# Cross attention and a quantised feed-forward on one core: every engine's calls written out in another order

## The chip, the cores and the metric

The kernel runs on one core of a Trainium2 chip, in one launch. The metric is the device time in microseconds (us) of that launch, as the median of the runs of a kernel. The engines are PE (TensorE, matrix products and transposes into PSUM), DVE (VectorE), ACT (ScalarE), POOL (GpSimd) and SP, which here only issues DMAs. Each engine works through its own list of instructions in order; a wait on a semaphore holds up all that stands behind it on that engine.

## What is computed

For 16 sequences of 56 tokens with 256 channels, each with its context of 64 channels:

```python
x = x + xattn(layernorm(x), ctx, Wq, Wkv, Wout)      # 16 heads of 16 channels, causal mask
x = x + ffn(layernorm(x), w_gate, w_up, w_down)

def xattn(q, ctx, Wq, Wkv, Wout):
    qp = q @ Wq.T ; k, v = split(ctx @ Wkv.T)
    scores = einsum('bhqd,bhkd->bhqk', qh, kh) / 4   # masked to k <= q: keys beyond 56 are never seen
    return (softmax(scores) @ vh) @ Wout.T

def qlinear(x, w):                                   # ternary weights, activations in 8 bits per token
    wq = clip(round(w / ws), -1, 1), ws = mean|w| + eps
    xq = clip(round(x / xs), -128, 127), xs = max|x| / 127 + eps
    return (xq @ wq.T) * xs * ws

ffn(y) = qlinear(silu(qlinear(y, w_gate)) * qlinear(y, w_up), w_down)      # 256 -> 1024 -> 256
```

## The kernel before

The 896 tokens are worked on in two tilings. Attention goes by eight **pairs** u = 0..7 of two sequences (112 tokens); the projections, the norms and the feed-forward go by seven **tiles** t = 0..6 of 128 tokens.

For a pair, PE writes the scores of all heads into four PSUM banks `sc` (`scores`, L1077); DVE takes the maxima (`score_maxima`, L806) and subtracts them (`subtract_maxima`, L813), which frees `sc` for the next pair; PE transposes the result (`transpose_scores`, job "tr"); ACT takes the exponentials into `pT` (L428); PE multiplies them with V (`products_with_v`, job "pv"); DVE divides by the sums (`divide_by_sums`, L825); PE transposes the attention (job "aT"), ACT reads it.

For a tile, PE projects with Wout (job "op"), DVE adds the residual (L847) and takes the statistics (L859); POOL makes the factors (`moments_to_factors` L502 and L504, `power` L509) and normalises into `y_sb` (L515); DVE takes the largest magnitude of each token (`token_maxima`, L871), its scale (L878) and the reciprocal (L885); POOL rounds (`round_tokens`, L578) and multiplies the scales (`gate_up_scales`, L561); PE transposes the codes (job "xqT"), ACT reads them. Then, in two halves c = 0, 1 of 512 columns: PE writes gate and up into the four banks `sc` (`gate_up`, L1142), ACT takes the SiLU of the gate (L692), DVE multiplies it with up into `h_sb` (`gate_times_up`, L902). After both halves DVE takes the largest magnitude (`gated_maxima`, L909), its scale (L916) and the reciprocal (L923); POOL, ACT or, for the last half of all, DVE rounds (`round_gated`, L350 and L638); PE transposes the codes (job "ht"), ACT reads them into `hT`, PE multiplies with the down weights (job "dn"), and ACT with POOL (L714, L599) or DVE alone (L942) makes the output, which SP sends out.

The weights of gate, up and down become ternary on the way: sums of magnitudes on ACT, their mean through PE (job "mean"), rounding on POOL (`round_weights`, L587, six pieces), signs on ACT (`ternary_signs`, L674, six pieces), then a transposing DMA for each of the three matrices (L452).

What sets the order: the loop over **slots** `for s in range(SLOTS)`, written once for each engine, calls the functions with s, and tables such as `OP_SLOTS`, `AMAX_SLOTS`, `ROUND_SLOTS`, `SIGN_SLOTS` and `MISC_JOBS` say what is done in which slot. Gate and up begin in slot 8, after all eight scores. Four PSUM banks `bank0` to `bank3` are shared by all other products in turn: job number n of `misc_no` takes bank n mod 4, and waits until job n - 4 has been read.

Of the kernel before, what the change touches and what calls it, by code (L numbers as in the profile page):

```python
# [17 lines left out]
NT_SLOT0 = 8  # L18
GU0 = NT_SLOT0
HT0 = GU0 + 2  # L20
DN0 = HT0 + 1
OP_SLOTS = [3, 4, 5, 6, 7, 9, 10]
AMAX_SLOTS = [4, 5, 6, 7, 8, 10, 11]
XQ_SLOTS = [6, 6, 8, 9, 10, 12, 13]
LN1_SLOTS = {-1: [1, 2, 3, 4, 5], 0: [6], 1: [], 2: [], 3: []}
ABS_SLOTS = {(0, 'scalar'): [0], (1, 'scalar'): [1], (3, 'scalar'): [2]}
MEAN_SLOTS = [1, 4, 4]
ROUND_SLOTS = [2, 2, 4, 4, 5, 6]
SIGN_SLOTS = [3, 3, 6, 6, 6, 7]
WARM_PRODUCTS = 6  # L30
WARM_MORE = {('wkvT', 0): 1}

# [6 lines left out]
MISC_JOBS = {-1: [('wkvT', 0), ('ctxT', 0), ('wqT', 0), ('k', 0, (0, 1), (0, 1)), ('xT', 0), ('ctxT', 1), ('wkvT', 1), ('q', 0, 1),  # L44
      ('k', 1, (0, 4), (1,)), ('k', 0, (1, 4), (1,))],
 0: [('xT', 1), ('k', 1, (0, 4), (0,)), ('k', 0, (1, 4), (0,)), ('q', 1, 2), ('v', 0), ('v', 2), ('xT', 3), ('xT', 2)],
 1: [('q', 2, 4), ('xT', 5)],
 2: [('v', 1), ('v', 3)],
 3: [('xT', 4), ('woT', 0), ('xT', 6), ('q', 4, 6)],
 4: [],  # L50
 5: [('q', 6, 8)]}

VECTOR_READS = [('k', 0, (0, 1), (0, 1)), ('v', 2), ('xT', 4), ('xT', 2), ('xT', 6), ('q', 4, 6), ('woT', 0), ('wkvT', 0), ('ctxT', 1),
 ('xT', 5), ('q', 1, 2)]

SUM_TILES = [5, 6]
AT_BEHIND = [3, 5, 8]
SUB_BEHIND = {0: 0, 1: 0, 2: 10, 3: 3}

WIDE = [('k', 0, K_FIRST, (0, 1)), ('k', 0, K_REST, (0,)), ('k', 0, K_REST, (1,))]
KEY_GROUPS = [[], [(0, 2), (2, 4)]]
WIDENINGS = {0: [], 1: [(1, 1, 1), (1, 1, 0)], 2: [(1, 0, 0), (1, 0, 1)], 3: [], 4: [], 5: []}

ROUNDER = [('gpsimd', 'gpsimd'), ('scalar', 'gpsimd'), ('scalar', 'scalar'), ('gpsimd', 'gpsimd'), ('gpsimd', 'gpsimd'),
 ('gpsimd', 'gpsimd'), ('scalar', 'vector')]

# [4 lines left out]

def xattn_ffn(nc, x, ctx_512, wq, wkv, wout, w_gate, w_up, w_down, out):
# [40 lines left out]
    assert [t for s in sorted(LN1_SLOTS) for t in LN1_SLOTS[s]] == list(range(DV, NT)) and max(LN1_SLOTS) <= OP_SLOTS[0]
    K_JOBS = [job for s in sorted(MISC_JOBS) for job in MISC_JOBS[s] if job[0] == "k"]
    Q_JOBS = [job for s in sorted(MISC_JOBS) for job in MISC_JOBS[s] if job[0] == "q"]


    misc = {s: list(MISC_JOBS.get(s, [])) for s in range(-1, SLOTS)}  # L160
    for w in range(3):
        if w < 2:
            misc[MEAN_SLOTS[w]] += [("mean", w)]
    for t in range(NT):
        misc[XQ_SLOTS[t]] += [("xqT", t)]

# [4 lines left out]
    misc_no = {job: n for n, job in enumerate(misc[-1])}  # L171
    for s in range(SLOTS):
        at_jobs = [("aT", s - 2)] if 0 <= s - 2 < NP - 1 else []
        tr_jobs = [("tr", s - 1, 0), ("tr", s - 1, 1)] if 0 <= s - 1 < NP else []
        op_jobs = [("op", OP_AT[s])] if s in OP_AT else []
        pv_jobs = [("pv", s - 1)] if 0 <= s - 1 < NP else []
        ht_jobs = ht_halves(s - HT0) if 0 <= s - HT0 < NT else []
        dn_jobs = [("dn", s - DN0)] if 0 <= s - DN0 < NT else []
        at_last = [("aT", NP - 1)] if s == NP else []
# [1091 lines left out]
```

## Time and profile before

| | us |
|---|---|
| median of 3 runs | 86.26 (86.23 to 86.41) |
| span of the profiled execution, first to last instruction | 84.4 |
| what lies around the span, by the median | 1.86 |
| PE busy | 77.3 |
| DVE busy | 66.8 |
| ACT busy | 57.1 |
| POOL busy | 47.2 |

No time of the profiled execution itself is listed beside its span, so 86.26 - 84.4 = 1.86 us is taken as what lies around it. In the rows below, a row of a timeline has the start, the duration, the engine, the line of the kernel, the operation with output and inputs, and the count of instructions that are drawn together; in square brackets stands the idle time of the engine before it and what ended that. The distance from one start to the next is what an instruction costs its engine; the duration runs until its result is written.

### The profile page before, as it was taken

What the parts mean: (1) busy time and instruction counts of PE and PEld (TensorE: products, weight loads), DVE (VectorE), ACT (ScalarE), POOL (GpSimd) and SP (SyncE); (2) the same over time, 40 slices, a digit from 0 to 9 for tenths busy, and PEclk for the clock granted to TensorE, in tenths of its full rate; (3) what the DMA queues carried; (4) which work ended last, traced back from release to release, by engine and by line L of the source; (5) the groups of instructions that cost most, each with busy time, mean ns of one, the idle gap of its engine ahead of it and who ended that gap; (6) DMA issues with size and microseconds to landing.
All of it is one profiled execution on the core that took longest, in us unless ns stands there. A gap on an engine that the chain in (4) does not pass through costs nothing.

```text
span 84.4 us, 2742 instructions
## 1 busy us (share of the span) xinstructions
PE 77.3 (92%) x1035; PEld 56.4 (67%) x1035; DVE 66.8 (79%) x160; ACT 57.1 (68%) x101; POOL 47.2 (56%) x117
## 2 busy tenths in 40 slices
PE   5999999999999999999999998999968899998840
PEld 2367748798889878788787787575535565765530
DVE  3564986996847988997799993589999999999740
ACT  0615376999879984234079978947469999985630
POOL 5650488789992006379584846303887309668030
PEclk9999999999999999999999999999999999999997
DMA  1876899970000049400000297600000000110233
GB/s 15 235 241 238 190 378 353 380 309 25 0 8 0 4 82 83 91 0 12 0 0 8 59 189 143 113 0 0 0 0 0 0 0 0 62 41 29 66 124 124
DMA packets 11748, 7.60 MB, mean 90 GB/s; under 512 B 6552, under 2 KB 11480, under 8 KB 11736
## 3 DMA queue, kind: packets, MB, share of 16 engines
q1 hardware_dynamic: 11068, 6.93, 31.5%
q10 hardware_dynamic: 668, 0.51, 1.9%
q8 instruction: 8, 0.13, 0.7%
q14 instruction: 4, 0.03, 0.1%
HBM read 4.95 MB, written 0.92 MB: 69 GB/s over the span
## 4 chain that ended last, share of the span: by engine, by line
PE 68%; DVE 12%; issue 5%; DMA 4%; ACT 3%; POOL 3%; ACTq 1%; POOLq 0%; DVEq 0%
PE bank L985 36%; PE sc L985 14%; PE bank L1115 9%; DVE amax L909 4%; DMA ctx_sb<-in_ctx_dram 4%; DVE h_sb L902 4%; PE bank L1139 3%; PE bank L1052 2%; ACT hT L638 2%; PE bank L1200 2%; POOL wf_sb L350 2%; PE bank L1044 1%; DVE amax L871 1%; ACT wf_sb L692 1%; DVE stats L856 1%
## 5 line engine op out<-in xcount | busy, mean ns | idle before, releaser
L985 PE MATMUL sc<-wT,xqT 128*128 128x512 bf16 x56 | 13.7, 380 | 1.3 <-DVE h_sb L902 1.3
L692 ACT ACTIVATE wf_sb<-sc,s_out 128x512 f32<-128x512 f32 x14 | 9.4, 707 | 3.1 <-PE sc L985 1.9
L350 POOL TENSOR_SCALAR wf_sb<-h_sb,r_tok 128x512 f32<-128x512 f32 x9 | 6.2, 696 | 8.5 <-DVE r_tok L923 8.3
L902 DVE SCALAR_TENSOR_TENSOR h_sb<-sc,s_out,wf_sb 128x512 f32<-128x512 f32 x14 | 9.9, 745 | 1.1 <-ACT wf_sb L692 1.1
L428 ACT ACTIVATE pT<-bank 128x448 f32<-128x448 f32 x16 | 7.9, 546 | 4.2 <-PE bank L1115 3.9
L985 PEld LDWEIGHTS bank<-v_wide,pT 128*64 128x64 f32 x256 | 8.2, 138 | 2.4 <-issue 2.3
L985 PEld LDWEIGHTS sc<-wT,xqT 128*128 128x128 bf16 x56 | 5.1, 98 | 6.9 <-DVE h_sb L902 2.4
L810 DVE TENSOR_REDUCE mx<-sc 128x16 f32<-128x896 f32 x8 | 8.7, 1088 | 1.2 <-PE sc L985 1.2
L985 PE MATMUL bank<-v_wide,pT 128*64 128x34 f32 x256 | 9.0, 225 | 0.4 <-issue 0.3
L502 POOL TENSOR_SCALAR veps<-mv 128x1 f32<-128x1 f32 x13 | 2.5, 192 | 11.4 <-DVE mv L865 7.6
L819 DVE TENSOR_TENSOR shifted<-sc,mx 128x896 f32<-128x896 f32 x8 | 8.7, 1086 | 0.1
L909 DVE TENSOR_REDUCE amax<-h_sb 128x1 f32<-128x1024 f32 x7 | 8.5, 1220 | 0.2
L1115 PE MATMUL bank<-ident,shifted 128*128 128x128 f32 x64 | 8.5, 276 | 0.0
L985 PE MATMUL bank<-wdT,hT 128*128 128x256 bf16 x56 | 7.2, 272 | 0.9 <-ACT hT L638 0.9
L638 ACT ACTIVATE hT<-bank 128x1024 bf16<-128x1024 f16 (+1 forms) x7 | 6.8, 972 | 1.8 <-PE bank L1200 1.7
L985 PE MATMUL bank<-woT,attnT 128*128 128x256 f32 x28 | 7.4, 387 | 0.2
L985 PE MATMUL bank<-xnT,wqT 128*128 128x224 f32 (+1 forms) x40 | 7.4, 328 | 0.1
L1115 PEld LDWEIGHTS bank<-ident,shifted 128*128 128x128 f32 x64 | 7.0, 141 | 0.5 <-issue 0.2
L509 POOL TENSOR_TENSOR rstd<-veps,minus_half 128x1 f32<-128x1 f32 x13 | 7.2, 550 | 0.0
L985 PEld LDWEIGHTS bank<-xnT,wqT 128*128 128x128 f32 x40 | 6.2, 190 | 1.0 <-ACT k_wide L391 0.6
L587 POOL TENSOR_SCALAR wf_sb<-wf_sb,w_inv 128x1024 f32<-128x1024 f32 x6 | 6.7, 1122 | 0.0
L674 ACT ACTIVATE tern<-wf_sb,minus_magic 128x1024 bf16<-128x1024 f32 x6 | 6.6, 1153 | 0.1
(115 smaller groups left out, 158.1 us busy)
## 6 DMA issues: line engine op xcount, KB each, us to landing
wf_sb<-in_L_ffn_w_gate_dram SPq DMA_DIRECT2D x1, 1024.0 KB, 5.6
wf_sb<-in_L_ffn_w_up_dram SPq DMA_DIRECT2D x1, 1024.0 KB, 9.5
wf_sb<-in_L_ffn_w_down_dram SPq DMA_DIRECT2D x1, 1024.0 KB, 11.5
out_dram<-k_wide SPq DMA_DIRECT2D x7, 128.0 KB, 1.8
x_sb<-in_x_dram SPq DMA_DIRECT2D x1, 512.0 KB, 4.8
wq_sb<-in_L_xattn_Wq_dram ACTq DMA_DIRECT2D x1, 256.0 KB, 3.6
x_sb<-in_x_dram SPq DMA_DIRECT2D x1, 256.0 KB, 3.9
wo_sb<-in_L_xattn_Wout_dram SPq DMA_DIRECT2D x1, 256.0 KB, 6.0
```

The lines of the kernel that those rows point to most:

```text
L350: ops.tensor_scalar(h_int[:, t % 2, c, :], h_sb[:, t % 3, GC * c:GC * c + GC], r_tok[:, 1, t:t + 1], CODED, ALU.mult, ALU.add).then_inc(hi ...
L428: last = nc.scalar.activation(pT[:, i % 2, n0:n0 + 4 * 2 * S].rearrange("p (m b q) -> p m b q", m=4, b=2), bank[:, :].rearrange("p (m b q) ...
L509: nc.gpsimd.tensor_tensor(rstd[:, i:i + 1], veps[:, i:i + 1], minus_half[:, 0:1], ALU.pow).then_inc(rstd_ready, 1)
L587: nc.gpsimd.tensor_scalar(piece, piece, w_inv[:, w:w + 1], MAGIC, ALU.mult, ALU.add).then_inc(w_int_ready, 1)
L638: return nc.scalar.activation(dst, src, ACT.Copy, scale=scale, bias=bias)
L692: nc.scalar.activation(g_sb[:, t % 2, GC * c:GC * c + GC], SC[:, j % 4, :], ACT.Silu, scale=s_out[:, 0, t:t + 1]).then_inc(silu_ready, 1)
L810: nc.vector.tensor_reduce(mx[:, u % R, :].rearrange("p (g h) -> p g h", g=NG4), scores_of(), axis=AX_X, op=ALU.max).then_inc(max_ready, 1)
L819: nc.vector.tensor_tensor(shifted[:, u % R, :, 0:S].rearrange("p (g h) k -> p g h k", g=NG4), scores_of(), mx[:, u % R, :].rearrange("p (g ...
L902: nc.vector.scalar_tensor_tensor(h_sb[:, t % 3, cols], SC[:, j % 4, :], s_out[:, 1, t:t + 1], g_sb[:, t % 2, cols], ALU.mult, ALU.mult).th ...
L909: nc.vector.tensor_reduce(amax[:, 1, t:t + 1], h_sb[:, t % 3, :], axis=AX_X, op=ALU.max, apply_absolute_value=True).then_inc(h_amax_ready, 1)
L985: return nc.tensor.matmul(*a, **k)
L1115: last = nc.tensor.transpose(bank[:, P * m:P * m + P], shifted[:, u % R, h0:h0 + 2, :].rearrange("p h k -> p (h k)"), ident[:, :])
```

## The change

The slots and their tables go. Each engine's calls are written out one by one, `scores(7)`, `job('xqT', 0)`, `transpose_attention(5)` and so on, and the list `JOBS` gives each PSUM job its number, in the order in which PE now calls them. The instructions are the same ones: each engine has as many as before (681 issued on PE, 162 on DVE, 104 on ACT, 121 on POOL, 21 on SP, without the hardware's own passes). Helper functions for a product on POOL (`multiply_gated`, `copy_up`) are added and never called, since every entry of `PRODUCER` is "vector". The waits are for the same data; where a wait counted slots it now counts calls.

```diff
-    misc_no = {job: n for n, job in enumerate(misc[-1])}
...
+    misc_no = {job: n for n, job in enumerate(JOBS)}
...
-            for s in range(NT_SLOT0, SLOTS):
...
-                transpose_scores(s)
...
-                misc_products(s)
-                output_projection(s)
-                products_with_v(s)
-                gate_up(s, 0)
...
+            output_projection(4)
+            transpose_scores(7)
+            gate_up(0, 0)
+            products_with_v(6)
+            products_with_v(7)
+            gate_up(0, 1)
...
```

**PE, end of the attention.** `shifted` are the scores of a pair on their way to the exponentials, `pT` the exponentials, `attnT` the attention, `y_int` the codes of a tile, `sc<-wT,xqT` gate and up. Before, from the scores of the last pair on:

```order
L985 MATMUL sc<-k_wide,qT 64x112 x16
L1139 MATMUL bank<-ident,attn 128x128 x2
L1115 MATMUL bank<-ident,shifted 128x128 x8
L985 MATMUL bank<-woT,attnT 128x256 x2
L985 MATMUL bank<-v_wide,pT 64x34 x16
L1115 MATMUL bank<-ident,shifted 128x128 x8
L1139 MATMUL bank<-ident,attn 128x128 x2
L1073 MATMUL bank<-ident_h,y_int 128x128 x2
L985 MATMUL bank<-v_wide,pT 64x34 x16
L985 MATMUL sc<-wT,xqT 128x512 x4
```

Now, from the same place:

```order
L1049 MATMUL sc<-k_wide,qT 64x112 x16
L1137 MATMUL bank<-ident_h,y_int 128x128 x2
L1194 MATMUL bank<-ident,attn 128x128 x2
L1173 MATMUL bank<-ident,shifted 128x128 x8
L1137 MATMUL bank<-ident_h,y_int 128x128 x2
L1049 MATMUL bank<-woT,attnT 128x256 x2
L1173 MATMUL bank<-ident,shifted 128x128 x8
L1049 MATMUL sc<-wT,xqT 128x512 x4
L1049 MATMUL bank<-v_wide,pT 64x34 x32
L1049 MATMUL sc<-wT,xqT 128x512 x8
```

The products with V of pair 6 stood ahead of the last transposes of scores and now stand behind them, behind the first half of gate and up, together with those of pair 7; the codes of tiles 0 and 1 are transposed after the scores of pair 7 instead of in the two slots before.

**DVE, around the maxima of the last pair** (`mx<-sc`, `shifted<-sc,mx`). Before:

```order
L834 TENSOR_TENSOR attn<-bank,rden 128x256
L810 TENSOR_REDUCE mx<-sc 128x16
L871 TENSOR_REDUCE amax<-y_sb 128x1
L819 TENSOR_TENSOR shifted<-sc,mx 128x16x56
L878 TENSOR_SCALAR s_tok<-amax 128x1
```

Now, from the subtraction of pair 6 on:

```order
L819 TENSOR_TENSOR shifted<-sc,mx 128x16x56
L840 TENSOR_TENSOR x_sb<-bank,x_sb 128x256
L858 TENSOR_REDUCE amax<-y_sb 128x1
L850 BN_STATS stats<-x_sb 128x6
L863 TENSOR_SCALAR s_tok<-amax 128x1
L829 RECIPROCAL rden<-bank 128x16
L833 TENSOR_TENSOR attn<-bank,rden 128x256
L868 RECIPROCAL r_tok<-s_tok 128x1
L854 BN_AGGR mv<-stats 128x2
L812 TENSOR_REDUCE mx<-sc 128x16
```

The token maximum of tile 2 stands three calls behind the subtraction of pair 6 and ahead of the maxima of pair 7; before, the token maximum in that slot was one of tile 3 and stood between maxima and subtraction.

**POOL, ahead of that token maximum**: the second norm of tile 1 and of tile 2 (each a `veps`, `negm`, `rstd`, `y_sb`). Before, from the normalised tile 1 to the normalised tile 2:

```order
L515 TENSOR_SCALAR y_sb<-x_sb,negm,rstd 128x256
L587 TENSOR_SCALAR wf_sb<-wf_sb,w_inv 128x1024 x2
L578 TENSOR_SCALAR y_int<-y_sb,r_tok 128x256
L561 TENSOR_TENSOR s_out<-w_scale,s_tok 128x2
L502 TENSOR_SCALAR veps<-mv 128x1
L504 TENSOR_SCALAR negm<-mv 128x1
L509 TENSOR_TENSOR rstd<-veps,minus_half 128x1
L515 TENSOR_SCALAR y_sb<-x_sb,negm,rstd 128x256
```

Now, between the same two:

```order
L439 TENSOR_SCALAR y_sb<-x_sb,negm,rstd 128x256
L490 TENSOR_SCALAR wf_sb<-wf_sb,w_inv 128x1024 x2
L426 TENSOR_SCALAR veps<-mv 128x1
L428 TENSOR_SCALAR negm<-mv 128x1
L448 MEMSET ident_h 128x128
L388 AFFINE_SELECT ident_h<-ident_h 128x128
L490 TENSOR_SCALAR wf_sb<-wf_sb,w_inv 128x1024
L483 TENSOR_SCALAR y_int<-y_sb,r_tok 128x256
L433 TENSOR_TENSOR rstd<-veps,minus_half 128x1
L470 TENSOR_TENSOR s_out<-w_scale,s_tok 128x2
L439 TENSOR_SCALAR y_sb<-x_sb,negm,rstd 128x256
```

A third piece of weights and the identity `ident_h`, which was built in the lead-in, have come in between the normalised tile 1 (first row) and the normalised tile 2 (last row); the rounding is that of the same tile.

**DVE, the gated tiles.** Before, for each tile:

```order
L902 SCALAR_TENSOR_TENSOR h_sb<-sc,s_out,wf_sb 128x512 x2
L909 TENSOR_REDUCE amax<-h_sb 128x1
L916 TENSOR_SCALAR s_tok<-amax 128x1
L923 RECIPROCAL r_tok<-s_tok 128x1
L902 SCALAR_TENSOR_TENSOR h_sb<-sc,s_out,wf_sb 128x512 x2
```

Now, from the products of tile 4 to those of tile 5:

```order
L888 TENSOR_REDUCE amax<-h_sb 128x1
L881 SCALAR_TENSOR_TENSOR h_sb<-sc,s_out,wf_sb 128x512
L893 TENSOR_SCALAR s_tok<-amax 128x1
L881 SCALAR_TENSOR_TENSOR h_sb<-sc,s_out,wf_sb 128x512
L898 RECIPROCAL r_tok<-s_tok 128x1
L888 TENSOR_REDUCE amax<-h_sb 128x1
L881 SCALAR_TENSOR_TENSOR h_sb<-sc,s_out,wf_sb 128x512
```

The first product of the next tile is put between the maximum of a tile and its scale, the second between the scale and its reciprocal.

## Rows read from the trace of the kernel before

**Rows 1.** The page's first line: span and number of instructions.

```profile
span 84.4 us, 2742 instructions
```

**Rows 2.** Stretches: length, then busy us of PE, PEld, DVE, ACT, POOL, clock, DMA.

```profile
15.35:51.40 36.05, 35.53 (x648) 29.70 (x648) 30.81 (x68) 26.01 (x46) 22.94 (x47) 1.00 0.31 68
...
56.67:78.57 21.90, 20.00 (x150) 12.39 (x147) 21.07 (x43) 17.78 (x29) 13.47 (x31) 1.00 0.04 13
```

**Rows 3.** Timeline of DVE, one gated tile and the start of the next.

```profile
69.52 1.41 DVE L902 SCALAR_TENSOR_TENSOR h_sb<-sc,s_out,wf_sb 128x512 f32<-128x512 f32 x2
70.96 1.22 DVE L909 TENSOR_REDUCE amax<-h_sb 128x1 f32<-128x1024 f32 x1
72.22 0.15 DVE L916 TENSOR_SCALAR s_tok<-amax 128x1 f32<-128x1 f32 x1
...
72.52 1.41 DVE L902 SCALAR_TENSOR_TENSOR h_sb<-sc,s_out,wf_sb 128x512 f32<-128x512 f32 x2
```

**Rows 4.** Timeline of DVE: first one product alone, then both of tile 1.

```profile
58.74 0.73 DVE L902 SCALAR_TENSOR_TENSOR h_sb<-sc,s_out,wf_sb 128x512 f32<-128x512 f32 x1
...
58.74 1.39 DVE L902 SCALAR_TENSOR_TENSOR h_sb<-sc,s_out,wf_sb 128x512 f32<-128x512 f32 x2
```

**Rows 5.** Timeline of POOL: second norm of tile 1, weights, rounding; identity in the lead-in.

```profile
5.87 0.30 POOL L464 TENSOR_SCALAR_AFFINE_SELECT ident_h<-ident_h 128x128 f16<-128x128 f16 x1
...
36.19 0.19 POOL L502 TENSOR_SCALAR veps<-mv 128x1 f32<-128x1 f32 x1 [0.35 <-DVE mv L865]
...
36.61 0.56 POOL L509 TENSOR_TENSOR rstd<-veps,minus_half 128x1 f32<-128x1 f32 x1
37.36 0.56 POOL L515 TENSOR_SCALAR y_sb<-x_sb,negm,rstd 128x256 f32<-128x256 f32 x1 [0.19 <-POOL rstd L509]
37.89 2.22 POOL L587 TENSOR_SCALAR wf_sb<-wf_sb,w_inv 128x1024 f32<-128x1024 f32 x2
40.09 0.48 POOL L578 TENSOR_SCALAR y_int<-y_sb,r_tok 128x256 f32<-128x256 f32 x1
```

**Rows 6.** Timeline of DVE: maxima and subtraction of the last pair.

```profile
46.91 1.09 DVE L810 TENSOR_REDUCE mx<-sc 128x16 f32<-128x896 f32 x1 [0.21 <-PE sc L985]
...
48.24 1.08 DVE L819 TENSOR_TENSOR shifted<-sc,mx 128x896 f32<-128x896 f32 x1
```

**Rows 7.** Timeline of PE: products with V of pair 6, last transposes of scores.

```profile
49.30 1.13 PE L985 MATMUL bank<-v_wide,pT 128*64 128x34 f32 x32
50.36 1.09 PE L1115 MATMUL bank<-ident,shifted 128*128 128x128 f32 x8
```

**Rows 8.** Timeline of ACT: a piece of signs, last exponentials, table, first SiLU.

```profile
48.98 1.15 ACT L674 ACTIVATE tern<-wf_sb,minus_magic 128x1024 bf16<-128x1024 f32 x1
51.05 0.98 ACT L428 ACTIVATE pT<-bank 128x448 f32<-128x448 f32 x2 [0.92 <-PE bank L1115]
52.05 1.28 ACT L628 ACT_TABLE_LOAD   x1
...
53.96 0.69 ACT L692 ACTIVATE wf_sb<-sc,s_out 128x512 f32<-128x512 f32 x1
```

**Rows 9.** Timeline of DVE: first gated maximum, last reciprocal of a gated tile.

```profile
56.67 1.22 DVE L909 TENSOR_REDUCE amax<-h_sb 128x1 f32<-128x1024 f32 x1
...
78.40 0.17 DVE L923 RECIPROCAL r_tok<-s_tok 128x1 f32<-128x1 f32 x1
```

**Rows 10.** Stretch of ACT alone: length, busy us, clock, DMA.

```profile
56.67:62.70 6.03, 3.30 (x6) 1.00 0.00 0
```

**Rows 11.** Timelines of ACT and DVE after the last gated reciprocal.

```profile
77.52 1.02 ACT L638 ACTIVATE hT<-bank 128x1024 bf16<-128x1024 f16 x1 [1.01 <-PE bank L1200]
78.60 0.72 ACT L638 ACTIVATE wf_sb<-h_sb,r_tok 128x512 f32<-128x512 f32 x1
...
81.80 0.48 DVE L942 SCALAR_TENSOR_TENSOR k_wide<-bank,s_out,x_sb 128x256 f32<-128x256 f32 x1 [1.16 <-PE bank L985]
```

**Rows 12.** DMA issues: output and input, queue, count, median us to landing.

```profile
wdT<-tern SPq DMA_TRANSPOSE x1, 4.5
```

More of the change, by code:

```diff
@@ L727, in _, with read @@
[L727 to L742 removed]
+            def read(*job):
+                read_misc(act, copy, job)
@@ new lines, in _ @@
+            read('v', 1)
+            read('v', 3)
+            ternary_signs(0)
+            read('tr', 2, 0)
+            read('aT', 1)
+            read('tr', 2, 1)
+            sum_magnitudes(2)
+            ternary_signs(1)
+            read('aT', 2)
+            read('tr', 3, 0)
+            read('tr', 3, 1)
+            read('aT', 3)
+            read('tr', 4, 0)
+            read('mean', 1)
+            read('tr', 4, 1)
+            read('q', 6, 8)
+            ternary_signs(2)
+            ternary_signs(3)
@@ new lines, in _ @@
+            read('aT', 4)
+            read('tr', 5, 0)
+            read('tr', 5, 1)
+            read('xqT', 0)
+            read('aT', 5)
+            read('tr', 6, 0)
+            read('tr', 6, 1)
+            read('xqT', 1)
+            read('tr', 7, 0)
+            read('tr', 7, 1)
+            table(ACT.Silu)
+            silu_gate(0, 0)
+            ternary_signs(4)
+            silu_gate(0, 1)
+            read('aT', 6)
+            silu_gate(1, 0)
+            silu_gate(1, 1)
+            read('aT', 7)
@@ new lines, in job, with output_projection @@
+            def job(*of):
+                write_misc(of)
+            def output_projection(t):
+                need = (P * (t + 1) - 1) // (2 * S)
+                pe.wait_ge(x_in[x_part(t)], 16)
+                bank = take_bank(("op", t))
+                wait_read(pe, ("woT", 0), *[("aT", u) for u in range(need + 1)])
+                whole = t in SUM_TILES
+                if whole:
+                    mm(bank[:, 0:C], ident[:, :], x_sb[:, t, :], start=True, stop=False)
+                for a in range(HALVES):
+                    last = mm(bank[:, 0:C], attnT[:, a, P * t:P * t + P], woT[:, a, :],
+                              start=(a == 0 and not whole), stop=(a == HALVES - 1))
+                last.then_inc(misc_written, 1)
@@ new lines, in down_projection @@
+            def down_projection(t):
+                bank = take_bank(("dn", t))
+                if t == 0:
+                    pe.wait_ge(wt_in[2], 16)
+                for c in range(NC8):
+                    if c % HC == 0 and c // HC < len(ht_halves(t)):
+                        wait_read(pe, ht_halves(t)[c // HC])
+                    last = mm(bank[:, 0:C], hT[:, t % 2, c, :], wdT[:, :, c, :],
+                              start=(c == 0), stop=(c == NC8 - 1))
+                last.then_inc(misc_written, 1)
@@ new lines, in _ @@
+            job('q', 1, 2)
+            job('xT', 3)
+            job('xT', 2)
+            scores(1)
+            transpose_scores(0)
+            job('q', 2, 4)
+            job('xT', 5)
+            job('mean', 0)
+            products_with_v(0)
+            scores(2)
+            transpose_attention(0)
+            job('xT', 4)
+            transpose_scores(1)
+            job('woT', 0)
+            job('v', 1)
+            products_with_v(1)
+            scores(3)
+            transpose_scores(2)
```

1168 lines of the change are left out of this document (625 added, 543 removed), and 11 rows, old and new, of the table JOBS.

## The prediction, made before the changed kernel was run

> **What bounds the kernel now.** I read the page first, then the chain of waits in order of time, then the timelines engine by engine, and last the stretches that they suggest. The profiled span is 84.4 us [rows 1]; the median of the runs is 86.26, so 1.86 us lie around the span, and I make the sum against the span and add them back. The reader should see two stages with two bounds. Up to about 51 us PE is never idle for long: 35.53 of 36.05 us between the second scores and the last transposes of scores [rows 2], with DVE, ACT and POOL below nine tenths. From the first gated maximum to the last gated reciprocal, 56.67 to 78.57 [rows 9], DVE is busy 21.07 of 21.90 us [rows 2] and the chain runs through it: products, maximum, scale, reciprocal, and on to the next tile's products. A gated tile costs 69.52 to 72.52 = 3.00 us there [rows 3]. The tail of 84.4 - 78.57 = 5.83 us then turns the last tile into output. So the time is set by when the DVE run begins, how long it is, and the tail. I follow the changed order by hand through these three, with the durations and start-to-start distances of the rows and 0.1 us for a signal between engines (my estimate: half of the 0.21 that DVE sat idle on PE's scores in [rows 6]).
>
> **Up to the last scores: nothing.** No instruction is added or removed, so PE's sum stays. In the lead-in POOL does more at once (three norms and a widening ahead of tile 3's), which I estimate to leave PE 0.5 us short once near 15 us; it is made good at the first product with V, which waits for exponentials in either order. The codes of tiles 0 and 1 move behind the scores of pair 7, which brings these some 0.3 us forward. I take 0, with 0.4 us to either side.
>
> **A new wait ahead of the maxima of pair 7.** On DVE the token maximum of tile 2 now stands ahead of them, and it needs `y_sb` of tile 2 from POOL. POOL's run up to there, from tile 0's moments at about 36.15 on (they stand behind the division of pair 3): two norms of 1.75 each, as 36.19 to 37.36 + 0.56 shows for one; two pieces of weights, 2.22; 0.42 for the factors of tile 2 (36.19 to 36.61); the identity, 0.7 by its select of 0.30 and a memset with a link between (an estimate, 0.5 to 0.8); a third piece, 1.1; rounding 0.48; power 0.55 and a small scale product of about 0.2; normalising 0.55 [rows 5]. Sum: 9.7, so `y_sb` is there at 45.9. DVE then does that maximum, tile 2's statistics, a scale, the division of pair 5 and two small ones, 1.6 in all, and reaches the maxima of pair 7 at 47.6, where before it was 46.91. From there to the subtraction is now 1.13, since the token maximum that made it 1.33 [rows 6] is gone: it starts at 48.73 and ends at 49.8, against 49.32. Behind that subtraction waits PE, for about 1 us in all.
>
> **What the moved products with V give.** Before, the last transposes of scores began at 50.36, behind the products of pair 6 which began at 49.30 [rows 7]. With those behind them they wait for the subtraction alone: 49.95, 0.4 earlier. Exponentials then end at 51.55 instead of 52.03, the table load follows, and the first SiLU, which came 1.91 behind the start of the load because two reads stood in front of it [rows 8], comes 1.4 behind it: 53.0 instead of 53.96. Gate and up of the first half are written by 51.8, so the step that gives the change its name hides fully, and the SiLU gains 1.0.
>
> **What DVE makes of it: nothing.** The first product waits on DVE behind tile 3's token maximum, whose `y_sb` has to go statistics (after the projection, 50.05) - factors - power - normalising, each on POOL: 52.8. Scale, division of pair 6 and reciprocal bring the product to 54.1. The second product stands behind tile 4's token maximum; POOL holds its norm behind a rounding that waits for that reciprocal, so it comes at 55.5, and the product at 55.9. One piece of signs (1.15, [rows 8]) now stands ahead of the second SiLU, but ends by 54.7. The first gated maximum: 55.93 + 0.75 + 0.04 = 56.7, before 56.67. Term: 0.0.
>
> **The DVE run: -1.65.** Two products without a wait between them cost 1.39, where one takes 0.73 [rows 4]: the second starts 0.66 after the first, some 0.08 before the first has written. A call that needs the one before it starts 0.04 after that has written: 70.96 + 1.22 to 72.22 [rows 3]. The new order puts a call of the next tile between every two that depend: maximum to product 1.14, product to scale 0.65, scale to product 0.08, product to reciprocal 0.65, reciprocal to next maximum 0.13, together 2.65 instead of 3.00. Six tiles: -2.1. The small calls of tiles 4 to 6 of the norms are spread in the same way: -0.35. Against that DVE waits for `y_sb` of tiles 5 and 6 in two new places, 0.2 and 0.6 by POOL's chains: +0.8. ACT has to deliver two SiLUs per 2.65 us; by my count it does so with 0.1 to 0.5 us to spare. Last reciprocal: 56.7 + 20.25 = 76.95, before 78.57.
>
> *A rule that speaks against this.* In the Trainium skill, VectorE: DVE Perf Modes, section "The DRAIN you can't avoid", says that after each operation the next does not start until the pipe is empty, and that leaving out semaphores between operations saves nothing. By that rule the interleaving would give 0 instead of -2.1. The pair in [rows 4] disagrees: its second product starts before the first is written.
>
> **The tail: +0.6.** ACT now has the last rounding (0.72) ahead of the read of tile 5's codes (1.02, [rows 11]), which before was over by 78.54; PE puts the transposes of tile 6 ahead of tile 5's product and does both last products behind that read. Rounding 76.97 to 77.7, read to 78.6, products 78.65 to 80.4, output on DVE 80.5 to 81.0, where it began at 81.80 [rows 11]; tile 5's output, which goes ACT and then POOL, is ready at about the same time, so that the two last DMAs queue at SP. End at 83.3 to 83.5. From the last reciprocal that is 6.45 instead of 5.83.
>
> **Covers.** The second transposing DMA starts at 43.1 and has to land by 50.9; at the 4.5 us of the third [rows 12] 3 us are left. The third starts at 59.3 instead of 50.1, lands at 63.8, and is needed at 67.8. If either cover went, PE would wait the excess, in full.
>
> **Sum.** 0.0 + 0.0 - 1.65 + 0.6 = -1.05: a span of 83.35, and 85.2 us with the 1.86.
>
> **The rivals.** *A. The chains overlap as little as before* (slower): a tile stays at 3.00 on DVE. Then the two waits for `y_sb` (0.8, less what slower products hide, so 0.2 to 0.8) and the tail remain: 84.4 + 0.8 to 1.4, or 87.1 to 87.7. It decides where a tile saves less than about 0.2 us, a sixth of what waits and tail add. [Rows 4] speak against it; that they show only products speaks for it. Chance 0.10. By the section of the Trainium skill named above, VectorE: DVE Perf Modes, this is the case that would hold.
>
> *B. POOL is later with tile 2* (slower): every us that `y_sb` comes after 45.9 goes to the subtraction of pair 7, the exponentials, and the run. From 1.05 us on the kernel is slower. One more piece of weights in the way is 1.1, and the lead-in or the mean of the last two weights could start POOL's run late by as much: 86.3 to 87.2, middle 86.8. For it: ten us of POOL without a gap, which no row of before has. Against: POOL's durations hardly vary. Chance 0.14.
>
> *C. ACT holds the run.* The change then doesn't do what it says: the products stand early, but their SiLUs are late. Two pieces of signs, 2.3 us, have come into the stretch in which ACT was idle 6.03 - 3.30 = 2.7 us [rows 8, 10], so the cover just holds; if half a us per three tiles is lost, the run gives -0.7 instead of -1.65: 86.15. Chance 0.18, for 85.9 to 86.4.
>
> *D. The waits for `y_sb` don't arise* (tiles 2, 3, 5, 6; my POOL chains are too long): up to 1.0 before pair 7 and 0.8 in the run come back, 83.5 to 84.6. Chance 0.13.
>
> **How the numbers follow.** My forecast, 84.6 to 85.9 with 85.2 as its time, has 0.45. A measurement can tell about 0.2%, or 0.17 us, from no change. Faster by more: the forecast, D, and half of C, 0.67. Within: 0.09, the rest of C. Slower: A and B, 0.24. The range for 8 in 10 takes the forecast, C, most of D and B: 84.0 to 87.0.
>
> **What would show it.** In the profile after: DVE idle for about 1 us, released by POOL's `y_sb`, ahead of the maxima of pair 7, and PE idle behind it; these missing is D, longer is B. The first SiLU 1 us earlier, but the first gated maximum within 0.3 us of 56.7. Gated maxima 2.65 us apart (A: 3.0; C: more than 2.65 with DVE idle and released by ACT's SiLU). From the last reciprocal to the end 6.4 us. Wrong I am if the second stage begins much later than 56.7, above all by way of a wait on PE before 45 us that I have not seen.

## The result, and the profile of the changed kernel

The changed kernel takes 85.61 us (median; 85.0 to 85.74) against 86.26 (86.23 to 86.67) of the kernel before beside it: a ratio of 0.9891, with a 95% interval of 0.985 to 0.9933. The forecast was 85.2 us, in a range of 84.0 to 87.0. The profiled execution took 85.69 us, with a span of 83.9. The medians count every execution and the ratios leave out the few that are over 1.5% longer than the fastest of the same kernel, which moves no median of this document by more than 0.07 us.

The page of the changed kernel: span, busy time of the engines, and the chain that ended last by engine.

```profile
span 83.9 us, 2741 instructions
...
PE 76.9 (92%) x1035; PEld 56.8 (68%) x1035; DVE 63.4 (76%) x160; ACT 57.4 (68%) x101; POOL 47.3 (56%) x117
...
PE 38%; POOL 20%; DVE 19%; issue 12%; ACT 4%; DMA 4%; POOLq 0%; DVEq 0%
```

The work is the same, but POOL has come into the chain with 20%: some 3 us of it lie in the lead-in (what comes ahead of the first scores), and most of the rest is POOL's work up to `y_sb` of tiles 2, 5 and 6, for which DVE waits, below. The stretches that answer to [rows 2], from the first gated maximum to the end of the last gated reciprocal, and from there to the end; columns as there.

```profile
56.95:77.14 20.19, 19.39 (x143) 12.58 (x144) 19.32 (x46) 18.33 (x32) 13.60 (x32) 1.00 0.16 33
77.14:83.90 6.76, 3.57 (x38) 2.88 (x36) 2.36 (x5) 2.59 (x4) 2.45 (x5) 1.00 0.35 118
```

The DVE run is 20.19 us long, where it was 21.90; the tail 6.76, where it was 5.83. The timeline of DVE shows how the run begins, what a tile costs in it and where it ends (answers to [rows 3, 6, 9]).

```profile
46.28 0.42 DVE L858 TENSOR_REDUCE amax<-y_sb 128x1 f32<-128x256 f32 x1 [0.88 <-POOL y_sb L439]
...
47.77 1.06 DVE L812 TENSOR_REDUCE mx<-sc 128x16 f32<-128x896 f32 x1
...
48.87 1.09 DVE L819 TENSOR_TENSOR shifted<-sc,mx 128x896 f32<-128x896 f32 x1
...
53.21 0.42 DVE L858 TENSOR_REDUCE amax<-y_sb 128x1 f32<-128x256 f32 x1 [1.66 <-POOL y_sb L439]
...
54.43 0.73 DVE L881 SCALAR_TENSOR_TENSOR h_sb<-sc,s_out,wf_sb 128x512 f32<-128x512 f32 x1
...
56.95 1.22 DVE L888 TENSOR_REDUCE amax<-h_sb 128x1 f32<-128x1024 f32 x1
...
61.90 0.42 DVE L858 TENSOR_REDUCE amax<-y_sb 128x1 f32<-128x256 f32 x1 [0.25 <-POOL y_sb L439]
...
66.29 0.42 DVE L858 TENSOR_REDUCE amax<-y_sb 128x1 f32<-128x256 f32 x1 [0.55 <-POOL y_sb L439]
...
72.90 1.22 DVE L888 TENSOR_REDUCE amax<-h_sb 128x1 f32<-128x1024 f32 x1
74.03 0.74 DVE L881 SCALAR_TENSOR_TENSOR h_sb<-sc,s_out,wf_sb 128x512 f32<-128x512 f32 x1
74.69 0.14 DVE L893 TENSOR_SCALAR s_tok<-amax 128x1 f32<-128x1 f32 x1
74.75 0.74 DVE L881 SCALAR_TENSOR_TENSOR h_sb<-sc,s_out,wf_sb 128x512 f32<-128x512 f32 x1
75.41 0.15 DVE L898 RECIPROCAL r_tok<-s_tok 128x1 f32<-128x1 f32 x1
75.53 1.22 DVE L888 TENSOR_REDUCE amax<-h_sb 128x1 f32<-128x1024 f32 x1
...
76.97 0.17 DVE L898 RECIPROCAL r_tok<-s_tok 128x1 f32<-128x1 f32 x1
```

There are four waits for `y_sb`, of tiles 2, 3, 5 and 6, and from one gated maximum to the next a tile now costs 72.90 to 75.53 = 2.63 us. The timelines of PE and ACT (answers to [rows 7, 8, 11]), first PE:

```profile
47.85 0.41 PE L1194 MATMUL bank<-ident,attn 128*128 128x128 f32 x2 [0.78 <-DVE attn L833]
...
50.25 1.04 PE L1173 MATMUL bank<-ident,shifted 128*128 128x128 f32 x8
...
78.95 1.91 PE L1049 MATMUL bank<-wdT,hT 128*128 128x256 bf16 x16
```

```profile
50.88 0.98 ACT L352 ACTIVATE pT<-bank 128x448 f32<-128x448 f32 x2 [0.89 <-PE bank L1173]
51.88 1.28 ACT L599 ACT_TABLE_LOAD   x1
...
53.29 0.67 ACT L640 ACTIVATE wf_sb<-sc,s_out 128x512 f32<-128x512 f32 x1
...
77.17 0.72 ACT L609 ACTIVATE wf_sb<-h_sb,r_tok 128x512 f32<-128x512 f32 x1
77.80 1.49 ACT L609 ACTIVATE hT<-bank 128x1024 bf16<-128x1024 f16 x2
```

PE stands still for 0.78 us behind DVE's division of pair 5, which comes late because DVE itself waited; at the end it makes both last products, sixteen matmuls, behind ACT's read of tile 5's codes, which stands behind a rounding. The seven output DMAs at SP (count, shortest, median and longest ns of an issue, first and last start):

```profile
L379 SPq DMA_DIRECT2D out_dram<-k_wide x7: 332/379/532, 73.9 to 81.7; - x7
...
DMA to landing us min/median/max: 1.7/1.8/2.2
```

DVE has written the last output at 80.89 + 0.48 = 81.37, and its DMA goes out at 81.7, behind that of tile 5.

### The profile page after: what moved, and what is told of

It is laid out like the page before. It is cut to its first block, busy times and chain, and to the rows that moved or that the text cites. A ratio compares the mean times of both kernels' runs of the same rounds, so it can differ in the third digit from the quotient of the medians.

```text
span 83.9 us, 2741 instructions
## 1 busy us (share of the span) xinstructions
PE 76.9 (92%) x1035; PEld 56.8 (68%) x1035; DVE 63.4 (76%) x160; ACT 57.4 (68%) x101; POOL 47.3 (56%) x117
## 4 chain that ended last, share of the span: by engine, by line
PE 38%; POOL 20%; DVE 19%; issue 12%; ACT 4%; DMA 4%; POOLq 0%; DVEq 0%
PE bank L1049 22%; PE sc L1049 7%; DVE h_sb L881 6%; PE bank L1173 5%; POOL wf_sb L490 4%; POOL rstd L433 4%; DMA wkv_sb<-_L_xattn_Wkv_expand_dram 4%; POOL y_sb L439 3%; DVE amax L888 3%; POOL wf_sb L274 2%; POOL veps L426 2%; DVE attn L833 2%; PE bank L1116 2%; PE bank L1194 2%; POOL negm L428 1%
## 5 line engine op out<-in xcount | busy, mean ns | idle before, releaser
L1049 PE MATMUL sc<-wT,xqT 128*128 128x512 bf16 x56 | 14.2, 380 | 0.7 <-DVE h_sb L881 0.6
```

Source lines behind the costliest of these rows:

```text
L1049: return nc.tensor.matmul(*a, **k)
```

## The experiments

Kernels made from the changed one are named by their edit. For each, three times are read off that bound the terms of the prediction: the first gated maximum, the end of the last gated reciprocal, and the tail from there to the end of the span. The third column tells when PE began the first scores, which no edit was meant to move.

| kernel | median, us | first scores | first gated max | last reciprocal ends | tail |
|---|---|---|---|---|---|
| before | 86.26 | 10.77 | 56.67 | 78.57 | 5.83 |
| changed | 85.61 | 11.26 | 56.95 | 77.14 | 6.76 |
| changed, once more | 85.23 | 10.76 | 56.39 | 76.55 | 6.75 |
| plain DVE run | 86.42 | 11.12 | 56.73 | 77.97 | 6.83 |
| before, DVE woven | 92.01 | 11.64 | 57.53 | 83.97 | 7.03 |
| before, DVE and POOL woven | 87.22 | 10.95 | 56.85 | 78.59 | 7.01 |
| gate and up moved back | 85.65 | 11.16 | 56.95 | 77.13 | 6.77 |
| tile 2 earlier on POOL | 84.20 | 10.85 | 55.53 | 75.69 | 6.81 |
| four tiles earlier on POOL | 83.79 | 10.76 | 55.00 | 75.23 | 6.77 |
| changed, output 5 on DVE | 84.77 | 10.83 | 56.47 | 76.62 | 6.38 |
| changed, rounding on POOL | 85.17 | 10.98 | 56.61 | 76.77 | 6.63 |
| all three | 83.69 | 10.85 | 55.07 | 75.30 | 6.70 |
| without the rounding | 83.62 | 10.88 | 55.11 | 75.34 | 6.36 |
| all three, two queues | 83.62 | 10.73 | 54.95 | 75.18 | 6.32 |

### The changed kernel once more

No edit.

> The changed kernel once more, unedited. In its profiled run, and in the two experiments timed first beside it, the first scores stood at 11.1 to 11.3 us; in all later experiments, whose lead-in is the same code, at 10.7 to 11.0. Theory (the lead-in takes either time from execution to execution, whatever the code): the first scores stand at 10.7 to 11.0 in this profile, or the times again fall into two groups about 0.4 us apart (85.0 to 85.3 and 85.6 to 85.8). Rival (the lead-in of this kernel is always the long one): 11.1 to 11.3 and 85.6 to 85.8, and the gain of 0.84 us with the output of tile 5 on DVE is the edit's alone.

Measured: 85.23 us (0.988, 0.985 to 0.9911, of the kernel before beside it), most executions between 85.06 and 85.30 and one at 85.72; first scores at 10.76. Where the half us of the first profile lay shows in the groups of PE's instructions between 5.4 and 6.6 us (busy us, mean ns of one | idle). Changed kernel, first profile:

```profile
L1049 PE MATMUL bank<-ident,ctx_sb 112*64 112x112 f32 x8 | 1.0, 400 | 0.0
L1049 PE MATMUL sc<-tern 128*128 128x512 bf16 x1 | 0.6, 607 | 0.0
```

The same kernel once more:

```profile
L1049 PE MATMUL bank<-ident,ctx_sb 112*64 112x112 f32 x8 | 0.6, 272 | 0.0
L1049 PE MATMUL sc<-tern 128*128 128x512 bf16 x1 | 0.4, 390 | 0.0
```

The same eight transposes of the context take 400 ns each in one execution and 272 in the other. The theory holds: the lead-in takes either time with the same code. What differs is in the last section. So the edits below are compared with 85.23 where their first scores stand at 10.7 to 11.0, and with 85.61 where they stand later.

### The weaving on DVE: taken out of the changed kernel

In the changed kernel a call of the next tile is woven in between every two calls that depend on each other; here DVE's gated calls of tiles 3 to 6 stand in plain order again.

```diff
             gated_maxima(3)
-            gate_times_up(4, 0)
             gated_scales(3)
-            gate_times_up(4, 1)
             invert_gated_scales(3)
+            gate_times_up(4, 0)
+            gate_times_up(4, 1)
...
```

> The changed kernel, with DVE's gated run of tiles 3 to 6 put back into the plain order (maximum, scale, reciprocal, two products), all else as changed. If the woven order is what pays (theory), these three tiles cost 3.00 instead of 2.63 us each on DVE: last reciprocal 1.1 us later less what an earlier rounding gives, 86.2 to 86.7 us, about level with the kernel before. If the gain comes from what stands earlier, from gate and up ahead of the products with V above all (rival), the time stays near 85.6.

Measured: 86.42 us (ratio to the kernel before 1.002, 1.000 to 1.004). DVE, plain run:

```profile
67.40 1.21 DVE L888 TENSOR_REDUCE amax<-h_sb 128x1 f32<-128x1024 f32 x1
...
70.38 1.22 DVE L888 TENSOR_REDUCE amax<-h_sb 128x1 f32<-128x1024 f32 x1
...
73.38 1.22 DVE L888 TENSOR_REDUCE amax<-h_sb 128x1 f32<-128x1024 f32 x1
```

A tile costs 73.38 - 70.38 = 3.00 us again, as in [rows 3], and the run from the first maximum to the last reciprocal is 21.24 us instead of 20.19. Three tiles at 0.37 are 1.1: the theory holds, and with the weaving taken out of half of the tiles the whole gain is gone.

### The weaving alone, put into the kernel before

```diff
                 gate_times_up(s, 0)
+                gated_scales(s - 1)
                 gate_times_up(s, 1)
+                invert_gated_scales(s - 1)
...
                 gated_maxima(s)
-                gated_scales(s)
-                invert_gated_scales(s)
```

> The kernel before, with nothing changed but DVE's gated run: scale and reciprocal of a tile stand behind the first and the second product of the next tile. Theory: up to 0.35 us for each of six tiles, less new waits for rounding that now comes later: 84.6 to 85.6 us, at least as fast as the whole change. Rival (the order of the other engines is needed for it): 86.0 to 86.5.

Measured: 92.01 us (1.0678, 1.0642 to 1.0715). Theory and rival both missed, by over 5 us. POOL, then DVE, in this kernel:

```profile
60.86 1.36 POOL L350 TENSOR_SCALAR wf_sb<-h_sb,r_tok 128x512 f32<-128x512 f32 x2 [6.01 <-DVE r_tok L923]
...
63.64 0.55 POOL L515 TENSOR_SCALAR y_sb<-x_sb,negm,rstd 128x256 f32<-128x256 f32 x1 [0.21 <-POOL rstd L509]
```

```profile
60.72 1.22 DVE L909 TENSOR_REDUCE amax<-h_sb 128x1 f32<-128x1024 f32 x1
64.22 0.42 DVE L871 TENSOR_REDUCE amax<-y_sb 128x1 f32<-128x256 f32 x1 [2.28 <-POOL y_sb L515]
```

In the old order POOL rounds a gated tile ahead of the second norm of a later tile. The rounding waits for a reciprocal that is now one tile later, the norm waits behind the rounding, and DVE stands still for 2.28 us until `y_sb` comes, twice (2.23 the second time). Some 0.9 us of the later start in the table is not the edit's: PE waited 1.16 us for the DMA of the context in this lead-in. PE's granted clock fell to 0.50 for some 2.6 us behind one of the waits, but that is not the loss either, since executions with a mean granted clock of 1.00 (91.86 to 92.28 us) are no faster than those with 0.974 to 0.976 (91.74 to 92.72).

The next kernel puts POOL's share one slot later as well:

```diff
-                round_gated(s, 0)
-                round_gated(s, 1)
+                round_gated(s - 1, 0)
+                round_gated(s - 1, 1)
...
-                down_scales(s)
+                down_scales(s - 1)
```

> The kernel before with DVE's scale and reciprocal of a gated tile woven between the next tile's two products (92.0 us by itself), and POOL's roundings and scales of a gated tile put one slot later, behind the second norm of the next tiles. Theory (the weaving is worth 0.3 us per tile; what made it slow alone was that POOL's norms of tiles 5 and 6 stood behind a rounding which waited for the later reciprocal): DVE has no wait of over 0.6 us for y_sb in the gated run, and the time is 84.8 to 86.0. Rival (weaving needs the changed order of PE and ACT too): over 87.

Measured: 87.22 us (1.0107, 1.0079 to 1.0134). The rival holds on the time. Of the 5.75 us that the weaving alone lost, POOL's order gives 4.79 back, and no wait for `y_sb` is left in the run, as the theory said. But the next engine is late, ACT, in DVE's row of tile 4:

```profile
69.45 0.75 DVE L902 SCALAR_TENSOR_TENSOR h_sb<-sc,s_out,wf_sb 128x512 f32<-128x512 f32 x1 [1.12 <-ACT wf_sb L692]
```

That SiLU stands behind two roundings on ACT which wait for the later reciprocal, and the tail is 1.2 us longer than in the kernel before. Of the three orders in which the weaving was run, only that of the changed kernel, with PE and ACT reordered as well as POOL, gains by it; ACT's order alone on top of POOL's was not tried.

### The step that gives the change its name: undone

```diff
             transpose_scores(7)
-            gate_up(0, 0)
             products_with_v(6)
             products_with_v(7)
+            gate_up(0, 0)
             gate_up(0, 1)
```

> The changed kernel, with the first half of gate and up of tile 0 put back behind the products with V of pairs 6 and 7, nothing else. Theory: the first product on DVE waits for the token maximum of tile 3 and for its own engine, not for this: within 0.2 us of 85.6. Rival (this move is what the change gains by): 0.7 us slower or more, 86.3 and above.

Measured: 85.65 us (0.9919, 0.9886 to 0.9951), span 83.9, the same as the changed kernel in its longer lead-in. The first SiLU comes at 53.76 instead of 53.29, held by gate and up, and the first product 0.13 later, but the first gated maximum stands at 56.95 in both. With the first scores 0.1 earlier here, the step is worth 0.1 us at most: what DVE waits for in front of the products, tile 3's `y_sb`, hides it. Whether it is worth more once that wait is gone was not tried.

### Tile 2 earlier on POOL

The identity goes back to the lead-in, and the fifth piece of weights behind tile 2.

```diff
             first_power(0)
+            half_identity()
...
-            half_identity()
-            round_weights(4)
             round_tokens(0)
             power(9)
             gate_up_scales(0)
             normalise_second(2)
+            round_weights(4)
```

> The changed kernel, with two calls of POOL moved out of the way of tile 2's second norm: the identity goes back to the lead-in, the fifth piece of weights behind that norm. Theory: y_sb of tile 2 comes 1.7 us earlier, DVE's idle 0.9 us ahead of the maxima of pair 7 and PE's 0.8 us behind them are gone, and the first SiLU, the first gated maximum and the end come 0.6 to 0.8 us earlier: 84.8 to 85.1. Rival (the wait is hidden by what follows, since tile 3's norm holds the first product anyway): within 0.2 us of 85.6.

Measured: 84.20 us (0.9758, 0.9735 to 0.978), below the range that the theory gave. DVE:

```profile
44.88 0.41 DVE L858 TENSOR_REDUCE amax<-y_sb 128x1 f32<-128x256 f32 x1
...
46.53 1.09 DVE L812 TENSOR_REDUCE mx<-sc 128x16 f32<-128x896 f32 x1
...
51.81 0.42 DVE L858 TENSOR_REDUCE amax<-y_sb 128x1 f32<-128x256 f32 x1 [1.65 <-POOL y_sb L439]
```

The wait of 0.88 us in front of pair 7 is gone. Against the changed kernel of equal lead-in the first gated maximum is 56.39 - 55.53 = 0.86 earlier and the time 85.23 - 84.20 = 1.03: the wait was paid in full. The expectation had been made against 85.6 and had taken the wait as partly hidden.

### Four tiles earlier on POOL

To the kernel above: tile 3 is normalised ahead of tile 4's factors, tile 4 ahead of tile 3's rounding, tile 6 ahead of the scales of gated tile 0 and the rounding of gated tile 1.

```diff
+            normalise_second(3)
             moments_to_factors(11)
             power(11)
-            normalise_second(3)
+            normalise_second(4)
             round_tokens(3)
...
+            normalise_second(6)
             down_scales(0)
```

> The experiment before (identity in the lead-in, fifth piece of weights behind the normalised tile 2, 84.2 us) with POOL's order changed at three more places: tile 3 is normalised ahead of the factors of tile 4, tile 4 ahead of the rounding of tile 3, tile 6 ahead of the scales of gated tile 0 and the rounding of gated tile 1. Theory (every wait of DVE for y_sb that lies in the chain is paid in full, up to the next thing that is late): the wait ahead of tile 3's token maximum (1.65 us) goes, but the first product then waits for its SiLU, which is written 0.45 us before the product begins now, and the second product for the second SiLU (0.55): the first gated maximum comes 0.5 us earlier, and the wait for tile 6 (0.53) goes from the run. 83.1 to 83.6 us. Rival (ACT and PE are as late as POOL there, and the products stay where they are): 83.9 to 84.3.

Measured: 83.79 us (0.9706, 0.9682 to 0.973), between the two. The first gated maximum is 0.53 earlier, as the theory had it. The wait for tile 6 is gone too, but another takes its place in DVE's timeline:

```profile
63.70 0.41 DVE L858 TENSOR_REDUCE amax<-y_sb 128x1 f32<-128x256 f32 x1
...
66.53 0.75 DVE L881 SCALAR_TENSOR_TENSOR h_sb<-sc,s_out,wf_sb 128x512 f32<-128x512 f32 x1 [0.27 <-ACT wf_sb L640]
```

With this wait the tile behind it takes 65.05 to 68.17 = 3.12 us between maxima instead of 2.62, and the last one 2.83 instead of 2.63, so that what the removed wait gave is lost again: the last reciprocal is 0.46 earlier, not 1.0. The new wait comes from the edit itself. On POOL the rounding of gated tile 1 now stands behind tile 6's norm and ends 0.70 us ahead of the gated maximum at 65.05; in the second profile of the changed kernel it ended 1.94 ahead of the same maximum. PE waits 1.01 us for it with its transposes (there 0.40), ACT waits for those with its read of the codes (there 0.28), and the SiLU that DVE waits for stands behind that read:

```profile
64.84 1.02 ACT L609 ACTIVATE hT<-bank 128x1024 bf16<-128x1024 f16 x1 [0.89 <-PE bank L1248]
```

### The tail

The output of tile 5 made by DVE alone, instead of by ACT and then POOL:

```diff
-FINISHER = ['gpsimd', 'gpsimd', 'gpsimd', 'vector', 'vector', 'gpsimd', 'vector']
+FINISHER = ['gpsimd', 'gpsimd', 'gpsimd', 'vector', 'vector', 'vector', 'vector']
```

> The changed kernel, with the output of tile 5 made by DVE alone, ahead of that of tile 6, instead of by ACT and then POOL. Theory of the tail (outputs 5 and 6 are ready within 0.1 us of each other, so the last DMA is issued 0.3 us after the last output was written, behind the other issue): the output of tile 5 is ready by 80.5, the last DMA is issued as soon as DVE has written, and the tail from the last gated reciprocal to the end goes from 6.76 to 6.4 to 6.5 us; the median goes from 85.6 to 85.2 to 85.4. Rival (the issue does not hold the end, the landing does): the tail stays within 0.1 of 6.76.

Measured: 84.77 us (0.9825, 0.98 to 0.9851), tail 6.38. The theory holds for the tail; the median, below the 85.2 to 85.4 expected, has the shorter lead-in on top. The last DMA goes out at 80.9, with its data written at 80.86. The first half of tile 6 rounded on POOL instead of ACT, ahead of tile 1's output:

```diff
-    ('gpsimd', 'gpsimd'), ('scalar', 'vector')]
+    ('gpsimd', 'gpsimd'), ('gpsimd', 'vector')]
```

> The changed kernel, with the rounding of the first half of tile 6 on POOL instead of ACT, ahead of the output of tile 1, so that ACT reads the codes of tile 5 at once. Theory of the tail (ACT's rounding of 0.72 us stands in front of the read of tile 5's codes, and the last sixteen products with the down weights wait for that read): the read starts 0.3 us earlier, the last products begin 1.5 us after the last gated reciprocal instead of 1.8, and the tail goes from 6.76 to 6.4 to 6.5 us. Rival (POOL's rounding is later than ACT's, and the last half of the codes becomes what the products wait for): the products begin earlier, but pause before the last eight, and the tail stays at 6.6 or more.

Measured: 85.17 us (0.9864, 0.9835 to 0.9893), tail 6.63. The last products begin 78.33 - 76.77 = 1.56 us after the reciprocal instead of 1.81, as the theory had it, but half of that is lost again, as the rival's number had it and not for its reason: there is no pause between the products. DVE writes the last output at 80.75, 0.25 earlier behind the reciprocal, and from there to the end takes 2.65 us instead of 2.53; the outputs of tiles 1 and 2 are now later on POOL, so that their DMAs go out at SP closer ahead of the last ones. The four tiles earlier on POOL and these two edits together:

> Three edits together on the changed kernel: POOL's order as in the 83.79 us version (tiles 2, 3, 4 and 6 normalised earlier), the output of tile 5 on DVE alone, and the first half of tile 6 rounded on POOL. Theory (start of the gated run and tail are separate terms, so that their gains add): 0.35 from the output on DVE and 0.15 to 0.3 from the rounding come on top of 83.79, which gives 83.1 to 83.4 us, with a tail of 6.1 to 6.3 us from the last gated reciprocal. Rival (in the earlier version POOL or ACT is behind at the end, so that the tail edits bring nothing): 83.6 to 83.9.

Measured: 83.69 us (0.9715, 0.9687 to 0.9744), tail 6.70; the theory missed, and the time is the rival's (83.6 to 83.9). DVE's last output in it, and its output DMAs:

```profile
78.91 0.48 DVE L905 SCALAR_TENSOR_TENSOR k_wide<-bank,s_out,x_sb 128x256 f32<-128x256 f32 x1 [0.39 <-PE bank L1048]
```

```profile
L379 SPq DMA_DIRECT2D out_dram<-k_wide x7: 332/430/527, 72.4 to 79.7; - x7
```

The data is written at 79.39, the DMA issued at 79.7. The output of tile 2 left POOL late, so that five DMAs went out from 77.8 on, one behind the other, the four behind the first at 0.43 to 0.53 each. Without the rounding on POOL:

> The three edits together without the rounding on POOL: POOL's norms earlier, the output of tile 5 on DVE alone (83.69 us with the rounding). Theory (the rounding on POOL moved the outputs of tiles 1 and 2 back, so that SP issued five DMAs one behind the other and the last one 0.3 us after its data; without it that queue is gone): the tail from the last gated reciprocal is 6.4 us instead of 6.70, 83.3 to 83.5 us. Rival (the queue is not what the end waits for): 83.7 to 83.9.

Measured: 83.62 us (0.9691, 0.9658 to 0.9724), tail 6.36, the last DMA at 79.6 with its data written at 79.58. With the rounding, and the last two DMAs issued by ACT:

```diff
-            for t in range(NT):
+            for t in range(NT - 2):
                 sp.wait_ge(*finished(t))
...
             read('ht', 6, 0)
+            for t in range(NT - 2, NT):
+                act.wait_ge(*finished(t))
+                nc.scalar.dma_start(out_v[:, t, :], o_sb[:, t, :]).then_inc(out_done, 16)
```

> The three edits together, with the DMAs of the last two outputs issued by ACT, which has nothing behind its last read of codes, instead of SP. Theory (SP's queue at the end is the whole loss of the three): the last DMA is issued as soon as DVE has written, 0.3 us earlier, and the earlier products count in full: tail 6.2 to 6.4, 83.1 to 83.4 us. Rival (a DMA lands later when its neighbours are under way, whichever queue issues it): 83.6 to 83.9.

Measured: 83.62 us (0.9687, 0.964 to 0.9734), tail 6.32, the last DMA at 79.3 with its data written at 79.27. In both profiles the last DMA goes out with its data and the tail is as the theories said, so SP's queue held the end of the three together. The medians are 0.1 to 0.2 above the theories, that of the second within its rival's range, and do not tell the two apart, so that the earlier products of the second bring nothing that can be told.

These two have the lowest times here, 83.62 us, 2.6 us below the kernel before and 1.6 below the changed one (85.23); from the 83.69 and 83.79 of the two kernels before them that can't be told apart.

## Why the prediction held, and where it did not

*Span and forecast.* 83.35 us was forecast; 83.9 was profiled first and 83.3 in the second profile of the same kernel. Around the span lay 1.8 us (forecast 1.86). That the second so nearly meets the forecast is in part luck, as it hides two errors that cancel: the run began 0.3 us earlier than forecast, and the tail was 0.3 longer.

*Up to the last scores: 0, with 0.4 to either side.* This step failed in size. With equal first scores (10.77 and 10.76), the last scores begin at 45.70 in the second profile where in the kernel before they begin at 46.16: 0.46 were gained, of which the prediction had seen 0.3 and booked none. In the first profile the longer lead-in took that back. The lead-in was not in the prediction at all.

*The new wait for POOL's `y_sb` of tile 2.* It came: 46.24 instead of 45.9 in the first profile. POOL's run up to there took 36.55 to 46.24 = 9.69 us, where the sum of [rows 5] gave 9.7. DVE waited 0.88, PE 0.78 behind it (forecast: about 1). Taking the wait away showed its price, 0.86 at the first gated maximum. It was inside the sum only through the times of that paragraph; at that price it would have deserved a term of its own.

*Products with V, SiLU.* The last transposes of scores came at 50.25 instead of 49.95, since PE's output projection of tile 4 stood ahead of them and not the subtraction; the first SiLU at 53.29 for 53.0. (By the prediction's own rows the exponentials would have ended at 51.62 and not 51.55, which moves nothing.) The SiLU is 1.41 us behind the start of the table load, where 1.4 was taken. The Trainium skill, ScalarE: Activation LUTs, section "What ACT_TABLE_LOAD costs", gives 2.66 us for a switch of the table; the load of 1.28 agrees with its first part, and here nothing like the second part follows.

*First gated maximum: 56.7, term 0.0.* 56.95 and 56.39. The step that names the change gains 0.1 at most, as the undone version shows: the prediction's "hides fully" was right, and so was its reason, since DVE waits for `y_sb` of tile 3 (1.66) there.

*The DVE run: -1.65.* 20.19 against 21.90, -1.71; in the second profile 20.16. Each distance of the chain came out: maximum to product 1.13, to scale 0.66, to product 0.06, to reciprocal 0.66, to the next maximum 0.12, together 2.63 (forecast 2.65). The waits for tiles 5 and 6 are 0.25 and 0.55 (forecast 0.2 and 0.6). By tiles, the last three cost 0.37 less each and the first three together 0.60 less with those waits in them, so that about 0.3 is left there for the small calls (forecast 0.35). Rival A is out, by the plain run. The section "The DRAIN you can't avoid" of VectorE: DVE Perf Modes in the Trainium skill says that the next operation does not start until the pipe is empty. The prediction had weighed that as a gain of nothing from the weaving; 1.05 us for three tiles decide against it here. The section "Two Vector instructions with no wait between them" of the same page of the Trainium skill, to which the first one points, has the case that fits: a held instruction starts only when every earlier one has finished, and it is held where an operand begins in another quarter of the partitions than those before. All operands of these calls begin at the first partition. That this is the cause was not tried.

*Rivals B, C and D.* `y_sb` of tile 2 was 0.3 later than forecast with a lead-in 0.5 longer, so B did not happen; DVE was never released by a SiLU in the run, so C did not; all four waits were there, so D did not. The reordered kernels show that C was near: with POOL out of the way, ACT's SiLU is the next late thing, by 0.27.

*The tail: +0.6.* It was +0.93 and +0.92. The mechanism was right, and the term too small by 0.3. From the last reciprocal the products began after 1.81 (forecast 1.70) and took 1.91 for sixteen (1.75). The output was written 4.23 after the reciprocal (4.05), and from there to the end took 2.53 (forecast 2.3 to 2.5). In the kernel before, that last stretch took 2.12, with the last DMA issued as soon as its data was written; in the changed one it went out 0.33 after its data. The queue at SP had been named, and the forecast's end left 0.2 to 0.4 for it, but it had no term of its own; with the output of tile 5 on DVE, which takes the queue away, the tail is 6.38. The rest, 0.55 over the old tail, is the order itself. The last products end 1.81 + 1.91 = 3.72 behind the last reciprocal; in the kernel before they ended 3.19 behind it, with only eight left to do, since ACT's read of tile 5's codes was over when the reciprocal came [rows 11]. Now that read stands behind a rounding that waits for the reciprocal. The last products of the kernel before:

```profile
80.73 1.03 PE L985 MATMUL bank<-wdT,hT 128*128 128x256 bf16 x8 [0.56 <-ACT hT L638]
```

*Covers.* Both held: in the first profile the second transposing DMA was issued at 43.5 and the third at 59.6, the slowest of the three took 6.0 us to land, and PE's first use of them, at 51.12 and 68.10, waited for neither.

## What to carry to other kernels

Where one engine runs a chain of small dependent steps per tile, put a call of the next tile between every two steps, and look at what else the later steps release: here the weaving was worth 0.37 us per tile, and the kernel was 5.8 us slower where the order on the other engines had not been changed with it. An engine with idle time can still hold the chain by the order of its list: POOL was 56% busy, and moving a handful of its calls gained 1.4 us (85.23 to 83.79), more than the whole change did (86.26 to 85.23). At the end of a kernel, count the DMA issues as instructions: at 0.33 to 0.53 us each, two outputs that are ready together cost a third of a microsecond.

## What the runs showed of the hardware that was not expected

The lead-in of one and the same program takes times up to 0.5 us apart (first scores at 10.76 and at 11.26). The eight transposes of the context took 272 or 400 ns each, and the granted clock reads 1.00 in the rows of both. The durations point to PE's clock all the same. In the kernel before with DVE woven, PE stood idle for 2.54 us, and from 66.1 to 68.7 its granted clock reads 0.50, the lower of its two levels (1.2 GHz). Six products there take nearly twice as long as the same six later, at 1.00:

```profile
66.09 2.74 PE L985 MATMUL sc<-wT,xqT 128*128 128x512 bf16 x6 [2.54 <-DVE h_sb L902]
...
71.80 1.47 PE L985 MATMUL sc<-wT,xqT 128*128 128x512 bf16 x6 [0.90 <-DVE h_sb L902]
```

At the start of the changed kernel six products of the same shape take as long as those at 0.50:

```profile
1.04 2.74 PE L1049 MATMUL sc<-tern 128*128 128x512 bf16 x6 [1.04 <-DVE tern L768]
```

They do so in both of its profiles; the seventh took 607 ns in the first and 390 in the second. So by its durations PE begins at the lower level, and in the first profile it left it later, behind the transposes of the context. The other two profiles of edited kernels with late first scores (11.12 and 11.16, the plain run and the gate moved back) have these transposes slow too, 0.97 and 1.01 us for the eight; where the first scores of such a kernel stand at 10.73 to 10.98 they take 0.60. That it is the clock is read from durations alone, and what sets the moment was not found. The difference is as large as most of the terms that were argued over here, so that half a us between two kernels is not read before their first scores are compared.

An output DMA keeps SP for 0.33 to 0.38 us where it is issued alone, and in most cases for 0.43 to 0.53 where another has just gone out; one in the kernel before took 0.82.
